# Second-layer tiles between the steps of the last batch of the first layer

### What is the reference?

```python
# layer 0
x = x + a_alpha * _attention(_ada_rmsnorm(x, t, attn_gamma_w, attn_beta_w), W_q, W_k, W_v, W_o)
x = x + f_alpha * _swiglu(_ada_rmsnorm(x, t, ffn_gamma_w, ffn_beta_w), gate_w, hidden_w, out_w, out_b)
# layer 1
scale = cond @ norm_w.T + 1.0
h = x * (scale[:, None, :] * jax.lax.rsqrt(jnp.mean(x * x, axis=-1, keepdims=True) + EPS))
val, gate = jnp.split(h @ up_w.T, 2, axis=-1)
h = val * jax.nn.gelu(gate, approximate=False)
hq = act_quant(h)          # per row: round(h * 127 / max|h|), clipped, scaled back
wq = weight_quant(down_w)  # -1, 0, 1 times the mean of |w|
y = hq @ wq.T + x
```

### What does the change do?

The separate pipeline of the second layer is gone. Its tile step is cut into a first and a second half on every engine, and these halves are issued after the steps of the last batch: one half in steps 30 and 31 of iteration 7 and in most steps of iteration 8, both halves in steps 3 to 12 of iteration 8. That makes 44 halves, 22 steps of the tile pipeline, of which the first three only prepare; `run_after` issues the rest. To make this possible the weights of the second layer are prepared in iteration 7 (ternary weights in steps 18 to 25, `up_w` from step 29), the tiles get buffers of their own, and the last batch works in fewer PSUM banks: all its chunks use one bank, so that a chunk's gate and hidden products wait for the chunk just before, where they used to wait for the one before that. For the last batch the engines handle a chunk in the step in which TensorE computes it, not one step later.

```diff
-    Z_TERN = 4
+    Z_TERN = (18, 19, 20, 21, 22, 24, 25)
+    Z_UP = 29
+
+    Z_TILES = 30
+    Z_WHOLE = (3, 13)
...
+        HALVES = [1] * (STEPS - Z_TILES) + [2 if Z_WHOLE[0] <= z < Z_WHOLE[1] else 1 for z in range(STEPS)]
...
+        def run_between(i, z, first_half, second_half):
+            n = z - Z_TILES if i == B - 1 else z + STEPS - Z_TILES if i == B else -1
+            if n >= 0:
+                done = sum(HALVES[:n])
+                for half in range(done, done + HALVES[n]):
+                    (first_half, second_half)[half % 2](tile_at(FIRST_TILE + half // 2))
+
+        def run_after(first_half, second_half):
+            for step in range(FIRST_TILE + sum(HALVES) // 2, B * TT + L_DOWN):
+                first_half(tile_at(step))
+                second_half(tile_at(step))
...
+        def gh_bank(b, n):
+            return gen[0] if b == B - 1 else gen[n % 2]
...
         # ScalarE, at the end of a step
+                    for n, t in enumerate(T_GH):
+                        for b in at(z, t):
+                            if b == B - 1:
+                                tanh(b, n)
+                                a_high(b, n)
...
+                    run_between(i, z, first_half, second_half)
...
+            def first_half(at):
+                for b, t in at(L_HH3):
...
+                    act.copy(hp[0][:, :, a], h32_b[:, :, a]).then_inc(s["hh3"], 1)
+                for b, t in at(L_SQ3):
...
+                    act.activation(xn_b[:, t, :], xa[:, t, :], ACT.Square, accum_out=stat[:, 1, 0, t:t + 1]).then_inc(s["sq3"], 1)
+                for b, t in at(0):
+                    gelu(b, t, 0)
+            def second_half(at):
+                for b, t in at(0):
+                    gelu(b, t, 1)
...
         # VectorE, at the end of a step
+                    for n, t in enumerate(T_GH):
+                        for b in at(z, t):
+                            if b == B - 1:
+                                swiglu(b, n)
...
+                    run_between(i, z, first_half, second_half)
...
+            def first_half(at):
+                for b, t in at(L_XN3):
+                    norm_b(b, t)
+                for b, t in at(0):
+                    h_mul(b, t, 0)
+                for b, t in at(L_DOWN):
+                    finish(b, t)
+            def second_half(at):
+                for b, t in at(0):
+                    h_mul(b, t, 1)
+                for b, t in at(L_QT):
+                    q_copy(b, t)
+                for b, t in at(L_H3):
+                    scale_b(b, t)
+                for b, t in at(0):
+                    quantise(b, t)
...
         # TensorE
-                need(pe, "a_", NCH, b, n - 1)
+                need(pe, "a_", NCH, b, n if b == B - 1 else n - 1)
...
+                    if i == B - 1 and z in Z_TERN:
+                        ternary_weights(Z_TERN.index(z))
+                    for n in range(len(WG_UP) // 2):
+                        if i * STEPS + z == (B - 1) * STEPS + Z_UP + n:
+                            turn_up(n)
+                    run_between(i, z, first_half, second_half)
...
+            def first_half(at):
+                for b, t in at(0):
+                    unit(b, t, 0)
+                for b, t in at(L_DOWN):
+                    down(b, t)
+            def second_half(at):
+                for b, t in at(0):
+                    unit(b, t, 1)
+                for b, t in at(L_QT):
+                    q_transpose(b, t)
+                for b, t in at(L_XT3):
+                    norm_t_b(b, t)
...
-            run_pipeline(pe, iteration_b)
+            run_pipeline(pe, iteration)
+            run_after(first_half, second_half)
```

More of the change, by code:

```diff
@@ L139, in build @@
         v3 = sb("v3", [P, TT, H, VW])
+        stack_at = nc.sbuf_base
         qst = sb("qst", [P, H, S], BF16)
@@ L168, in build @@
         cwT_rows = oraw[0:C, 0:2 * D]
[L170 to L175, removed]
+        wup = [nc.alloc_sbuf_tensor_at(f"wup{n}", [P, KD, 2 * F], F32R, offset=stack_at + n * H * S * 2) for n in range(2)]
+        raw_hp = nc.alloc_sbuf_tensor_at("raw_hp", [P, 2 * KD * S], F32, offset=hp_at)
+        v3_flat = v3[:, :, :, :].rearrange("p t h w -> p (t h w)")
+        vst_all = vst[:, :, :, :].rearrange("p t h w -> p (t h w)")
+        raw_up = [v3_flat.rearrange("p (n i) -> p n i", i=D), raw_hp[:, :].rearrange("p (n i) -> p n i", i=D)]
+        raw_down = raw_hp[:, 0:KD * F]
+        tern = xn_flat.bitcast(BF16)[:, 0:KD * F]
+        tiles_p32 = [p32[:, n, :] for n in range(NP_BUF)]
+        ge = tiles_p32[0].rearrange("p (c t) -> p c t", c=2)
+        hb, q32 = tiles_p32[1:3], tiles_p32[3:5]
+        xn_b = tiles_p32[5].rearrange("p (t d) -> p t d", d=D)
+        xr_b = vst_all[:, 0:TT * D].rearrange("p (t d) -> p t d", d=D)
+        x1_b = vst_all[:, TT * D:2 * TT * D].rearrange("p (t d) -> p t d", d=D)
+        h32_b = qk3[:, :, :, :].rearrange("p a n t -> p (a n t)")[:, 0:2 * KD * S].bitcast(F32).rearrange("p (k t) -> p k t", k=KD)
+        qi = [v3_flat.bitcast(BF16)[:, F * n:F * (n + 1)] for n in range(2)]
+        qT = [v3_flat.bitcast(BF16)[:, F * (2 + n):F * (3 + n)] for n in range(2)]
         qs = sb("qs", [P, TT, 4])
         stage_q = qst[:, :, :].rearrange("p h t -> p (h t)").bitcast(F32)
-        stage_k = kst[:, :, :].rearrange("p h t -> p (h t)").bitcast(F32)
         raw_qkv = stage_q[:, 0:3 * KD * D].rearrange("p (n i) -> p n i", i=D)
@@ L203, in build, with two_banks @@
         wbank = gen + [pvb]
+        up_bank = smb + stb
+        tern_bank = [smb[n].bitcast(BF16) for n in range(2)]
+        def two_banks(b, pair):
+            return (0, 2) if b == B - 1 else pair
+        def gh_bank(b, n):
+            return gen[0] if b == B - 1 else gen[n % 2]
         qkv_bank = [smb[1], stb[0], stb[1]]
@@ L416, in iteration @@
                     stack(nxt, 1)
+                if i == B - 1:
+                    sp.wait_ge(s["v_st"], 16 * B)
+                    for n in range(2):
+                        if n == 1:
+                            sp.wait_ge(s["tern"], 1)
+                        sp.dma_start(raw_up[n], w["up_w"][n * F:(n + 1) * F, :].rearrange("(r p) i -> p r i", p=P)).then_inc(s["raw_up_load"], 16)
+                    sp.wait_ge(s["xn1"], TT * B)
+                    for b, t in [(0, t) for t in range(TT)]:
+                        load_tile(b, t)
@@ L417, in iteration, with load_tile @@
+                for z in range(STEPS):
+                    run_between(i, z, first_half, second_half)
                 if prev and not here:
                     store_x2(last)
-            run_pipeline(sp, iteration)
-            sp.wait_ge(s["x2_st"], 16 * B)
+            def load_tile(b, t):
+                if t == 0:
+                    sp.wait_ge(s["x2_st"], 16 * (b + 1))
+                need_sp("xn3", TT, b, t + 1 - TT)
+                sp.dma_start(xa[:, t, :], tile_of(x2_d, b, t)).then_inc(s[f"x2_ld{t}"], 16)
@@ L425, in tile_of @@
             def tile_of(t, b, n):
                 return t[bass.ds(b, 1), n * P:(n + 1) * P, :].rearrange("o p d -> p (o d)")
[L428 to L439, removed]
@@ L441, in _ @@
-            run_pipeline(sp, iteration_b)
+            def first_half(at):
+                for b, t in at(L_SQ3):
+                    if b > 0:
+                        load_tile(b, t)
+                for b, t in at(L_DOWN):
+                    need_sp("final", TT, b, t + 1)
+                    sp.dma_start(tile_of(out, b, t), x1_b[:, t, :]).then_inc(s[f"out_st{t}"], 16)
+            def second_half(at):
+                for b, t in at(0):
+                    if b == 0 and t == 0:
+                        sp.wait_ge(s["pv_mm"], NG * KT * B)
+                    need_sp("final", TT, b, t + 1 - TT)
+                    sp.dma_start(xr_b[:, t, :], tile_of(x2_d, b, t)).then_inc(s[f"xr_ld{t}"], 16)
@@ L524, in h_lo_b @@
                 a = slice(t * P, (t + 1) * P)
-                pool.tensor_tensor(hs[1][:, :, a], h32[:, :, a], hs[0][:, :, a].bitcast(F32), ALU.subtract).then_inc(s["hl3"], 1)
+                pool.tensor_tensor(hp[1][:, :, a], h32_b[:, :, a], hp[0][:, :, a].bitcast(F32), ALU.subtract).then_inc(s["hl3"], 1)
             def integers(b, t):
+                if b == 0 and t == 0:
+                    pool.wait_ge(s["up_t"], len(WG_UP))
                 need(pool, "q32_", TT, b, t + 1)
@@ L531, in integers @@
                 pool.tensor_scalar(qi[t % 2], q32[t % 2], -ROUND, 1.0, ALU.add, ALU.mult).then_inc(s["qi_"], 1)
[L533 to L543, removed]
+            def first_half(at):
+                for b, t in at(L_SQ3):
+                    rstd_b(b, t)
+                for b, t in at(L_HH3):
+                    h_lo_b(b, t)
+            def second_half(at):
+                for b, t in at(L_Q):
+                    integers(b, t)
+            run_pipeline(pool, iteration)
+            run_after(first_half, second_half)
         @block.scalar
@@ L582, in tanh @@
```

(192 more changed lines are left out.)

83 lines of the change are left out of this document (36 added, 47 removed).

### What does the profiler show before the change?

The page is one execution under the profiler, slowest core; times in us unless marked ns, Lnnn a source line. Parts: engine busy times, 40 slices in busy tenths (PEclk is TensorE's granted clock), DMA queues, the critical chain, the costliest instruction groups (busy, mean ns, idle before and its releaser), DMA issues.

```text
span 1185.5 us, 19054 instructions
## 1 busy us (share of the span) xinstructions
PE 1059.5 (89%) x6775; PEld 733.0 (62%) x6775; DVE 810.4 (68%) x1616; ACT 558.2 (47%) x1242; POOL 300.8 (25%) x372
## 2 busy tenths in 40 slices
PE   5788689998998999999899899979958799999997
PEld 4424146764674675567467557735848677777775
DVE  2776577578568756956876785676353568888886
ACT  2356357456556746655664574555512422222221
POOL 2311013212321321322132132202203323333331
PEclk8879789999999999999999999999978899999998
DMA  6464255352605525270561516140040101111211
GB/s 218 135 109 96 67 86 127 71 103 65 134 2 104 132 66 104 64 135 16 101 134 54 105 59 122 27 96 2 1 138 1 54 27 55 54 54 54 63 54 36
DMA packets 87949, 92.69 MB, mean 78 GB/s; under 512 B 10432, under 2 KB 85192, under 8 KB 86832
## 3 DMA queue, kind: packets, MB, share of 16 engines
q1 hardware_dynamic: 87040, 90.70, 33.6%
q10 hardware_dynamic: 816, 0.79, 0.2%
HBM read 61.68 MB, written 29.78 MB: 77 GB/s over the span
## 4 chain that ended last, share of the span: by engine, by line
PE 76%; DVE 13%; issue 4%; POOL 2%; DMA 2%; ACT 2%; SPq 1%; POOLq 0%; DVEq 0%; ACTq 0%
PE gen L952 29%; PE core L952 14%; PE pvb L1055 10%; PE core L1029 8%; PE core L1043 7%; DVE negmax L738 6%; PE gen L1244 2%; DVE xn L714 1%; PE pvb L1237 1%; ACT xn L558 1%; PE gen L1010 1%; DMA v_d<-v 1%; POOL stat L466 1%; PE gen L1093 1%; PE gen L975 1%
## 5 line engine op out<-in xcount | busy, mean ns | idle before, releaser
L738 DVE TENSOR_REDUCE negmax<-core 128x1 f32<-128x512 f32 x512 | 338.0, 686 | 187.3 <-PE core L1029 186.2
L570 ACT ACTIVATE p<-core 128x512 f32<-128x512 f32 x512 | 278.3, 597 | 160.2 <-PE core L1043 157.6
L1029 PE MATMUL core<-kst,qst 96*128 96x512 bf16 x512 | 196.3, 400 | 47.1 <-DVE negmax L738 28.7
L952 PE MATMUL gen<-hs,wgh 128*128 128x256 f32 x1536 | 220.7, 295 | 9.1 <-DVE a L792 5.8
L952 PEld LDWEIGHTS gen<-hs,wgh 128*128 128x128 f32 x1536 | 198.0, 191 | 27.8 <-DVE a L792 9.0
L952 PE MATMUL core<-wgh,hs 128*128 128x512 f32 x768 | 194.6, 403 | 1.8 <-POOL hs L525 1.8
L486 POOL TENSOR_TENSOR a<-a 128x256 fp32r<-128x256 f32 x128 | 93.9, 734 | 331.2 <-ACT a L588 331.2
L1043 PE MATMUL core<-qst,kst 99*128 99x512 bf16 x512 | 159.5, 392 | 2.6 <-DMA qst<-shift_d 2.6
L952 PEld LDWEIGHTS core<-wgh,hs 128*128 128x128 f32 x768 | 141.4, 191 | 30.5 <-POOL hs L525 2.2
L1029 PEld LDWEIGHTS core<-kst,qst 96*128 96x128 bf16 x512 | 46.6, 97 | 168.1 <-DVE negmax L738 80.6
L1055 PE MATMUL pvb<-p,vst 128*32 128x512 f32 x1024 | 127.3, 616 | 0.0
(11 more groups left out here) (149 smaller groups left out, 1221.8 us busy)
## 6 DMA issues: line engine op xcount, KB each, us to landing
parts_d<-qk SPq DMA_DIRECT2D x32, 384.0 KB, 2.6
qst<-parts_d SPq DMA_DIRECT2D x90, 128.0 KB, 4.7
kst<-parts_d SPq DMA_DIRECT2D x90, 128.0 KB, 7.9
v_d<-v SPq DMA_DIRECT2D x8, 1024.0 KB, 10.8
vst<-v_d SPq DMA_DIRECT2D x16, 512.0 KB, 5.1
xa<-in_x_dram SPq DMA_DIRECT2D x8, 512.0 KB, 5.4
xr<-in_x_dram SPq DMA_DIRECT2D x8, 512.0 KB, 4.1
x_d<-x SPq DMA_DIRECT2D x8, 512.0 KB, 5.7
```

The source lines that it names most:

```text
L570: act.activation(p32[:, ring(b, m), k * S:(k + 1) * S], stb[k], ACT.Exp, scale=SCALE).then_inc(s["exp_"], 1)
L738: dve.tensor_reduce(negmax[:, n // TT, n % TT:n % TT + 1], smb[n % 2], AX_X, ALU.max, negate=True).then_inc(s["smax"], 1)
L952: last = pe.matmul(out_, l, r, start=start and i == 0, stop=stop and i == len(passes) - 1, **kw)
L1029: pe.matmul(smb[n % 2], qst[0:KROWS, h, q * P:(q + 1) * P], kst[0:KROWS, h, :], start=True, stop=True).then_inc(s["smax_mm"], 1)
```

### What were the times without the change?

| | us |
|---|---|
| median of 3 runs | 1181.5 |
| profiled execution, its own time | 1187.3 |
| its span | 1185.5 |
| TensorE matmuls busy, whole span | 1059.5 (89%) |
| VectorE busy, whole span | 810.4 (68%) |
| ScalarE busy, whole span | 558.2 (47%) |
| one Tanh, 128x256 (mean) | 0.383 |
| one copy of a chunk's product (mean) | 0.407 |
| one of the two VectorE products of a chunk (mean) | 0.42 |
| one Square of a tile and its accumulator read (mean) | 0.415 and 0.188 |
| first matmul of the last batch's feed-forward | at 895.7 |
| first matmul of a second-layer tile | at 946.9 |

### Did it help?

The edit saved 1.6% of the run time.

The changed kernel takes 1166.74 us (median of 4 runs, 1158.41 to 1171.06) against 1182.67 us of the kernel before (4 runs, 1180.39 to 1188.71): ratio 0.9837, 95% interval 0.9802 to 0.9873. It is faster by 1.6%, where 1183 us and no change beyond 1% were given as the likeliest. The profiled execution has a span of 1166.2 us.

A forecast was written before the change was run, and what follows sets the result against it. Chunk slots bounded by a ring through ScalarE and VectorE with table loads, remaining tiles by TensorE. 862 + 7 + 4 + 78 + 15 x 7.0 + 14 + 92 + 25 = 1187 us; forecast 1183, range 1158 to 1200.

The forecast's parts named there:

- the price of a chunk slot: Last batch's chunk steps: two table loads of 1.28 us each, 7.0 us per slot on 15 slots; TensorE alone 5.55.
- The ring: Chunk slots, ScalarE and VectorE: chunk and tile pieces with two table loads per slot take 14.0 us per two slots, TensorE 11.1.
- last batch's stretch begins: Start of batch 7's dependent chain: 862 us plus 7 for 48 transposes moved before it.
- filling the tile pipeline: Before the whole-tile slots: filling the second layer's tile pipeline adds 4 us.
- whole slots: Batch 7's chain: ten whole-tile slots cost 71 us plus about 7 for the chain's own matmuls, 78 in all.
- chunk slots, with the four steps that hold no chunk: Last batch's feed-forward chunks with half tiles: 15 x 7.0 us, plus 14 for four slots without chunks.
- remaining tiles and tail: After the chunks: the 13 tiles left and the tail set the end, 92 + 25 us.
- The tail: End of the kernel, after the second layer's tiles: counted as 25 us, as in the kernel before.
- The faster case: Chunk slots: if Gelu's table also holds Tanh, slots stay at 5.55 us, end near 1161; over 1% faster given 0.36.
- The slower case: Ten whole slots: each chain hop waits behind a tile, 2 us more per slot, 1203 us; over 1% slower given 0.25.

### Why was the prediction wrong?

**The main cause of the gain: TensorE's waits in the last batch's stretch were removed, in two steps of about equal size.** With the second layer's weights prepared earlier and no tile interleaved, the kernel took 0.9905 of the time before (10 to 11 us less); with ten whole tiles as well, put into the steps of the last batch's dependent chain ahead of its feed-forward chunks, it took 0.9798 (about 13 us more off). Half tiles beside the chunks brought nothing measurable on top: the whole change stands at 0.9837 (0.9802 to 0.9873), not separable from the chain's tiles alone at 0.9798 (0.9753 to 0.9843). The profiles say where it went. Boundaries are TensorE's instructions in the traces; a tile's steady period is 7.11 us (28 tiles in 199 us before), and the tiles issued in a stretch are taken off:

| us | before | weights alone | with tiles in the chain | with tiles beside the chunks | whole change |
|---|---|---|---|---|---|
| end of batch 7's last attention product | 865.1 | 870.9 | 868.3 | 870.1 | 871.7 |
| from there to the first chunk, less tiles | 30.6 | 23.6 | 16.6 | 23.0 | 16.6 |
| chunks to the last down product, less tiles | 38.1 | 36.9 | 37.3 | 40.8 | 39.8 |
| from there to the next tile's products | 13.1 | 6.0 | 0 | 0 | 0 |
| rest, less tiles | 11.1 | 10.8 | 11.1 | 10.5 | 10.6 |
| tiles: chain / chunks / rest | 0 / 0 / 32 | 0 / 0 / 32 | 10 / 0 / 22 | 1 / 8 / 23 | 10 / 8 / 14 |

(87.7 us to the first chunk less 10 x 7.11 is 16.6; 96.7 less 8 x 7.11 is 39.8.) The chain lost 14.0 us, half of it with the weights alone and half by the tiles. VectorE's work on the ternary weights had held TensorE for 8.1 us there, and the 24 products of the output projection behind these waits ran 4.99 us at a mean granted clock of 0.57, against 3.10 us at 1.00 with the weights moved. The gap before the tiles lost 13.1, 7.1 of it with the weights (the transposes of `up_w`) and 6.0 because the tile pipeline is already filled; with tiles beside the chunks only, these 6.0 go too, while the chain stays as long as with the weights alone. The stretch up to the last attention product grew by 6.6 (3.2 to 5.8 in the other three, which moved the same preparation into it), the chunks by 1.7, and the rest lost 0.5: 19.3 us less in all, as the spans say.

**The step that failed: the price of a chunk slot.** A chunk slot is a step with one feed-forward chunk and half a tile. The prediction put 7.0 us on each of 15 slots, because Tanh and Gelu alternate on ScalarE and it expected a table load of 1.28 us at each of the two turns. The changed kernel loads a table once at the first Gelu and never again; its regular slots take 5.63 us, about TensorE's own work (estimated 5.55). The inference went from "a load came with the first Gelu" to "Tanh is not in Gelu's table". The load showed only that Gelu is not in the first table; what else the second holds of Exp and Tanh it left open, since neither ran after a Gelu.

**The ring is real, and its price was roughly right.** The ring is the round that two chunks and a tile make through the queues of ScalarE and VectorE, in which each piece waits for the one before. With Exp for Tanh in the last batch's chunks, which are then another function, 31 loads appear from the first Gelu on, TensorE waits 19.0 us instead of 5.4 in the chunk stretch, and the kernel takes 1181.97 us, 0.9968 of before. The chunk stretch takes 116 us, where the sum with the loads had 119. Part of that agreement is luck. Two regular slots take 13.07 us where 14.0 were forecast, and the pieces that the prediction lists add up to more than it wrote: 14.4 us, or 15.0 with a tile's Square and accumulator read. Irregular slots, with longer waits and, behind two of them, a granted clock of 0.72 and 0.74 over 6 us, make up much of the difference. That the whole comes close to the forecast of 1183, which had assumed just these loads, also needs the other errors of its sum, below, to cancel. Neither engine of the ring is full: ScalarE is busy 65.6 and VectorE 61.0 of 116 us.

**The sum, term by term**, against the change's profile: last batch's stretch begins at 869 against 871.7; filling the tile pipeline 4 against 12.6 (the first tile's products start at 884.3, after its norm, transposes, split and low part on four engines); whole slots 78 against 75.1; chunk slots, with the four steps that hold no chunk, 119 against 96.7; remaining tiles and tail 117 against 110.1. The differences, +2.7 +8.6 -2.9 -22.3 -6.9, make -20.8 from 1187 to 1166.2; the slots' price, 15 x 1.37 = 20.6, is nearly all of it, and the smaller errors cancel. The forecast of 1183 lies 4 us under this sum, for which the prediction gives no reason. The tail was counted with two tiles in it that were counted again: of the last 25 us before, only about 11 are without tiles.

**The faster case was named and misjudged.** The prediction priced "Gelu's table also holds Tanh" at 1161 us and did not take it as the likeliest; 1166.74 was measured. (By its own sum of 1187 that case would end at 1165; 1161 follows from 1183.) The slower case, each hop of the chain behind a tile at 2 us per slot, did not come: the ten slots took 75.1 us with TensorE busy throughout, and the chain's own cost fell as above.

**What the chunks could have told.** Before the change TensorE was busy 33.7 of 34 us there, so tiles beside chunks had no wait to fill. Taking 8 tiles off, the stretch costs 39.8 us in the changed kernel against 37.3 bare, and 40.8 with tiles beside the chunks alone. In the changed kernel TensorE waits 5.4 us there, all of it behind VectorE, against 2.6 us bare. Whether the single bank or VectorE's longer queue is behind this was not tried. In the measured times these half tiles neither help nor hurt within what the runs resolve.

The Trainium skill, page "ScalarE: Activation LUTs", section "Table sets: the hidden batching unit", lists Tanh with Exp and with Sigmoid and names only gelu for its own set. The trace agrees that one load serves Exp and Tanh. On Gelu it shows more than the page's row names: Tanh ran right after Gelu without a load, so here the measurement decides.

Left open: which of the two weights counts for how much was read from the waits (8.7 us between the transposes of o and the output projection, 7.7 us between the last down product and the first tile), not tried apart. Nor was it tried apart how much of the chain's loss is the clock. The runs do not settle whether the chunk halves cost the 2.5 us that the profiles show.

### What carries over to other kernels?

Before work is put between steps, take the stretch's busy share: here a chain with TensorE busy half the time paid, and a loop with TensorE 99% busy gave nothing. Independent preparation (weights, tables) that sits in such a chain is worth moving first; it needs no interleaving and was about half of this gain. If two functions are to alternate on ScalarE, find out whether a table load falls between them before pricing it: a load seen at the second function says nothing about whether a third needs one.

### What did the runs show of the hardware?

- Tanh and Gelu run from one loaded table: 16 Tanh among Gelus with one load of 1.283 us. Exp and Gelu do not: with Exp in Tanh's place there were 16 loads before Gelu and 15 before Exp.
- A switch cost little beyond the load: Gelu ends at 1015.78, the load runs from 1015.80 to 1017.08, and Exp starts at 1017.09, 1.31 us after Gelu's end. The Trainium skill, page "ScalarE: Activation LUTs", section "What ACT_TABLE_LOAD costs", gives about 1283 ns for the load, which agrees, and 1380 ns more for a drain, which these rows do not show.
- The first half tile after the waits ran at half the clock: its 12 products took 5.46 us at a granted clock of 0.50 (884.3 to 889.5 us), the 1.2 GHz level, and 12 products a little later 2.91 us at 1.00 (891.1 to 894.0), the 2.4 GHz level. Just before, in the 12.6 us from 871.7 to 884.3, TensorE had been busy 6.4 and its clock was 0.95.
